# Both value products at the head of the next step, with the transpose of y and its projection behind them

## The edit

On TensorE the first half of the value product of item t-2, at the end of step t, moves to the head of step t+1, directly ahead of the second half, which also moves ahead of the projections of q and k. The transpose of y of an item moves from the end of its step to behind the value products of the next, and its projection stays in that next step. In late steps `p2(., 0)` comes ahead of the value products and of everything else. On ScalarE `copy_yT` moves from the end of a step to behind `copy_u` in the next one.

```diff
--- before.py
+++ after.py
@@ -501,7 +501,7 @@
                         nc.scalar.activation(words, self.zero[0:STACK_ROWS].unsqueeze(1).to_broadcast(
                             [STACK_ROWS, 2, BLK * GT // 2]), ACT.Copy).then_inc(cleared[slot], 1)
 
-                    for t in range(FIRST, B + 3):
+                    for t in range(FIRST, B + 4):
                         for w, offset in ((1, K_AT), (0, Q_AT)):
                             g = at(t, offset + HIGH_AT[w])
                             if g is not None:
@@ -512,10 +512,14 @@
                         late = t - 2 >= LATE
                         if not late and 0 <= t - 3 < B:
                             copy_u(t - 3)
+                        if not late and 0 <= t - 4 < B:
+                            copy_yT(t - 4)
                         if 0 <= t - 2 < B:
                             exp(0, t - 2)
                         if late and 0 <= t - 3 < B:
                             copy_u(t - 3)
+                        if late and 0 <= t - 4 < B:
+                            copy_yT(t - 4)
                         if 0 <= t - 1 < B:
                             copy_nm(t - 1)
                         if 0 <= t - 2 < B:
@@ -524,8 +528,6 @@
                             g = at(t, offset)
                             if g is not None:
                                 piece(g)
-                        if 0 <= t - 3 < B:
-                            copy_yT(t - 3)
                         n = NSLOT * GB // B
                         if l == 0 and t >= 0 and t % GB == 1 and t < B:
                             rows = self.xs[:].rearrange("(c p) d -> p c d", p=P)
@@ -795,6 +797,14 @@
                                                  start=True, stop=True)
                         if l == 1 and t == 0:
                             self.ffn1_weights_pe(pe, TAIL_BANK)
+                        late = t - 2 > LATE
+                        if late and 0 <= t - 2 < B:
+                            p2(t - 2, 0)
+                        if 0 <= t - 3 < B:
+                            pv(t - 3, 0)
+                            pv(t - 3, 1)
+                        if 0 <= t - 4 < B:
+                            transpose_y(t - 4)
                         for w, offset in ((1, K_AT), (0, Q_AT)):
                             for swapped in range(2 if rope else 1):
                                 g = at(t, offset + swapped)
@@ -802,16 +812,11 @@
                                     for back in range(1, GB):
                                         a_free(t - back)
                                     product(w, g, swapped)
-                        late = t - 2 > LATE
-                        if not late and 0 <= t - 3 < B:
-                            pv(t - 3, 1)
-                        if 0 <= t - 2 < B:
+                        if not late and 0 <= t - 2 < B:
                             if t == 2:
                                 pe.wait_ge(s["zeroed"], 3)
                                 pe.wait_ge(s["head_cols"], 16 * (SLOTS - 1))
                             p2(t - 2, 0)
-                        if late and 0 <= t - 3 < B:
-                            pv(t - 3, 1)
                         if 0 <= t - 4 < B:
                             output(t - 4)
                         if 0 <= t < B:
@@ -835,10 +840,6 @@
                         if 0 <= t < B:
                             p1(t, 2)
                             p1(t, 3)
-                        if 0 <= t - 2 < B:
-                            pv(t - 2, 0)
-                        if 0 <= t - 3 < B:
-                            transpose_y(t - 3)
                     if l == 1:
                         self.ffn1_pe(pe, s, B_BANK, A_BANK, P1_BANK, P2_BANK, PV_BANK, TAIL_BANK)
```

## The computation

```python
q = apply_rope(query @ Wq.T); k = apply_rope(key @ Wk.T); v = value @ Wv.T   # 16 heads x 8 channels
scores = einsum('bhqd,bhkd->bhqk', q, k) / sqrt(8)
attn = softmax(scores, axis=-1)
y = einsum('bhqk,bhkd->bhqd', attn, v)
x = x + y.transpose(0, 2, 1, 3).reshape(B, T, C) @ Wo.T
```

## Baseline

| | |
|---|---|
| timed runs, median (lowest to highest) | 725.97 us (724.07 to 729.39) |
| profiled execution: span, which is its time | 724.2 us |
| PE / DVE / ACT / POOL busy | 655.8 / 497.5 / 439.3 / 293.2 us |
| PE busy in 120 to 160 us (attention 0) | 38.8 of 40 us |
| PE busy in 560 to 600 us (attention 1) | 38.0 of 40 us |
| granted TensorE clock, mean | 0.957 |
| L761 (`pv`) on PE, 2048 instructions | 81.3 us busy |

### One profiled run, no edit

The page is one execution under the profiler, slowest core; times in us unless marked ns, Lnnn a source line. Parts: engine busy times, 40 slices in busy tenths (PEclk is TensorE's granted clock), DMA queues, the critical chain, the costliest instruction groups (busy, mean ns, idle before and its releaser), DMA issues. The chain is left out here.

```text
span 724.2 us, 19629 instructions
## 1 busy us (share of the span) xinstructions
PE 655.8 (91%) x6708; PEld 496.3 (69%) x6708; DVE 497.5 (69%) x1423; ACT 439.3 (61%) x756; POOL 293.2 (40%) x476
## 2 busy tenths in 40 slices
PE   5879999999978999999999997927899999997997
PEld 4646766766656777899999997714666766664553
DVE  6778888778862606566667776628799977765862
ACT  5348888888844343455555554516788888883443
POOL 5764545441131377771027600456674322212100
PEclk9989999999998999999999998968999999997999
DMA  7698775556107111332225412686454545300011
GB/s 216 98 130 132 156 131 113 108 102 101 38 16 239 58 56 63 119 116 81 75 77 137 108 57 83 131 121 126 99 100 103 92 79 81 54 2 1 30 43 44
DMA packets 73408, 67.26 MB, mean 93 GB/s; under 512 B 9041, under 2 KB 64226, under 8 KB 73058
## 3 DMA queue, kind: packets, MB, share of 16 engines
q1 hardware_dynamic: 58802, 52.37, 35.3%
q0 software_dynamic: 4096, 8.40, 4.6%
q10 hardware_dynamic: 10416, 5.25, 2.7%
HBM read 22.07 MB, written 16.65 MB: 53 GB/s over the span
## 5 line engine op out<-in xcount | busy, mean ns | idle before, releaser
L609 DVE TENSOR_REDUCE a_negmax<-psum 128x4 f32<-128x512 f32 x256 | 164.2, 684 | 6.9 <-PE psum L729 6.3
L476 ACT ACTIVATE temp<-psum 128x1024 f32<-128x1024 f32 x128 | 131.0, 1024 | 19.0 <-PE psum L747 12.8
L729 PE MATMUL psum<-a_k_stack,a_q_stack 96*128 96x256 bf16 x512 | 83.1, 280 | 8.0 <-DVE a_negmax L609 5.1
L761 PE MATMUL psum<-temp,a_v_st 128*18 128x128 f32 x2048 | 81.3, 276 | 4.3 <-ACT a_q_stack L491 1.1
L1389 PE MATMUL psum<-f_bxT,f_bw 128*128 128x128 f32 x624 | 82.6, 275 | 1.5 <-DVE f_bw L1240 1.5
L1403 PE MATMUL psum<-f_w,f_h 128*128 x624 | 82.3, 275 | 0.0
L407 POOL CAST a_nm_cols<-a_negmax 128x16 bf16<-128x16 f32 x64 | 13.6, 213 | 166.7 <-DVE a_negmax L609 166.5
L964 POOL DMA_INDIRECT xs<-scratch,slots x64 | 62.5, 976 | 44.5 <-DVE slots L1179 25.6
L747 PE MATMUL psum<-a_q_stack,a_k_stack 128*128 128x128 bf16 x1024 | 79.8, 222 | 0.5
L761 PEld LDWEIGHTS psum<-temp,a_v_st 128*18 128x18 f32 x2048 | 46.4, 97 | 45.8 <-issue 39.3
L1389 PEld LDWEIGHTS psum<-f_bxT,f_bw 128*128 128x128 f32 x624 | 75.8, 192 | 1.8 <-ACT f_bxT L1051 1.7
(11 more groups left out here) (195 smaller groups left out, 1204.4 us busy)
## 6 DMA issues: line engine op xcount, KB each, us to landing
a_k_stack<-a_k_parts SPq DMA_DIRECT2D x192, 64.0 KB
a_q_stack<-a_q_parts SPq DMA_DIRECT2D x96, 128.0 KB
xs<-zeros ACTq DMA_DIRECT2D x8, 640.0 KB, 5.1
f_w<-in_f_w SPq DMA_DIRECT2D x18, 256.0 KB, 5.1
scratch<-xs SPq DMA_DIRECT2D x18, 256.0 KB, 3.1
ys<-f_y_out SPq DMA_DIRECT2D x18, 256.0 KB
scratch<-in_ctx SPq DMA_DIRECT2D x16, 256.0 KB, 7.4
x<-in_x SPq DMA_DIRECT2D x8, 256.0 KB, 5.7
```

The source lines that it names most:

```text
L476: nc.scalar.activation(pt[:, unit].rearrange("p a b t -> p (a b t)"), ps[:, bank:bank + 2].rearrange("p a n -> p (a n)"), ACT.Exp, scale=S ...
L609: nc.vector.tensor_reduce(negmax[:, b % 2, :, 2 * unit:2 * unit + 2].rearrange("p n b -> p b n"), ps[:, P1_BANK + unit % 2].rearrange("p ( ...
L729: last = nc.tensor.matmul(ps[:, P1_BANK + unit % 2, 2 * j * P:2 * (j + 1) * P], q_cols(b, blk, STACK_ROWS), k_cols(b, blk, STACK_ROWS, sli ...
L761: last = nc.tensor.matmul(ps[32 * j:32 * j + V_COLS, PV_BANK, bass.ts(half, P)], v_st[:, b % 2, c0:c0 + V_COLS], pt[:, half, par, j], star ...
```

## Forecast, written ahead of the run

TensorE was taken to set the step in both attention stages. 726 us before, plus 11 us of net stall in late steps, plus 1 us in the other steps, gave 738 us, range 727 to 749.

## On the chip

The kernel now needs 2.7% more time.

The changed kernel took 746.16 us (median of 4 runs, 745.96 to 747.13) beside 725.57 us before: ratio 1.0273, 95% interval 1.0241 to 1.0306. It is slower by 20.6 us.

What follows compares the result with a forecast made beforehand.

Steps and rivals of the forecast that it cites:

- its largest term: Late attention steps: stall ahead of the output projection, 0.6 us net of the saving x 18 full steps = 11 us.
- That TensorE sets the step: Both attention stages: TensorE's instructions follow almost without idle time, ScalarE and VectorE behind it; a late step lasts 4.34 us.
- The stall in late steps: TensorE, ready at 1.83 us, waits for the copy of y until 2.55: 0.7 us, 0.6 less the saving.
- the next exponentials start 0.64 us after `p2(., 0)`: ScalarE, late steps: offset of exp(0) from p2 in the old trace, behind the 1.9 us for the copy of u.
- its 18 steps: The full late steps that the prediction charged 0.6 us each, 11 us in all.
- The other steps: The 46 steps besides the late ones: p2(., 0) or a projection covers the copies; about 1 us lost in all.
- The stall of the second value product behind the first: TensorE, the other 46 steps: second product waits 0.25 us for its exponentials, partly paid by saved switch and earlier copies.
- The saving: TensorE goes in and out of the value products once per step instead of twice: an estimated 0.1 us per step.
- The way to the other side: Strongest opposing case: fewer switches, earlier copies of u give -11.5 us over 46 steps, late stall only +5.5 us: 720 us.

## Review

### Why the prediction was right, and which of its terms were too small

The forecast was 738 us, 727 to 749, that is 12 us more than before; 746.16 us were measured, 20.6 more. Its direction and its mechanism came true, its largest term was too small.

**The main cause.** Before the change, ScalarE copied y at the end of a step and TensorE multiplied it by Wo in the next step, so the copy was done in time; only at the end of each attention did TensorE wait for it, 0.37 us. After it, the transpose of y, its copy and the projection stand in one step, close together in TensorE's order. In the late steps, in which no projection of q, k or v lies between them, TensorE waits 0.95 us ahead of each output projection, and a step takes 5.14 us instead of 4.34. Moving the chain of y alone made the kernel 3.3% slower (751.6 us beside 727.21, with late steps of 5.16 us; some 5 us of that stand, in its trace, behind the attentions, where the granted clock was 0.86 instead of 0.91); pairing the value products alone changed nothing (727.47 us, ratio 0.9994, 0.9952 to 1.0036). The change as a whole gave 746.16 us beside 725.57.

**That TensorE sets the step held.** In a late step new idle time on TensorE came back in the length of the step. From start to start, the next instruction now follows the transpose of y after 1.28 us (209.34 to 210.62) where it took 0.17: 1.11 us more. The pair saves 0.12. Another 0.24 us comes back at a place that the prediction did not have: in the program the transpose of the maxima waits for the copy of u of its step. Before the change it began 0.15 us after that copy's end, and the scores ahead of it took 0.67 us from start to start (189.47 to 190.14); now the copy is long done and they take 0.43 (210.95 to 211.38). With 0.05 us of smaller differences that makes the 0.80 us. VectorE and ScalarE kept their busy time (497.5 to 499.7 and 439.3 to 434.1 us).

**The stall in late steps: the mechanism was right, its size too small.** The prediction had a stall of 0.7 us, 0.6 net, in 18 full steps: 11 us. Measured were 0.95 us of idle time (1.11 from start to start) and 0.80 net; 16 steps were full ones and grew by 12.4 us, and the late parts of both attentions by 16.3 us. The step that failed is "the next exponentials start 0.64 us after `p2(., 0)`", taken as holding after the change too. That offset was read from the old trace, where p2 was the wait that ended last. But `exp(0)` overwrites the buffer that the first value product of the item before reads, and waits for that product as well. Before the change the product was done in the previous step. After it, it comes behind p2 at the head, and `exp(0)` starts 1.30 us after p2, released by the value product. The copy of u, which the prediction let start at 1.9 us when the value products are done, starts at 2.22 us, when ScalarE is through with `exp(0)`; the copy of y follows at 2.49 and the projection at 2.82 us instead of 2.55.

**What part of the stall is the order on ScalarE.** With the two copies ahead of `exp(0)` in late steps, the stall was 0.41 us and a late step 4.60 us; the kernel took 735.93 us, 1.4% over the kernel before. So 0.54 of 0.95 us came from two short copies (0.38 and 0.28 us) queued behind exponentials of 1.02 us, and 0.41 us from the round trip from TensorE to ScalarE and back, with the copy of u ahead of that of y. The Trainium skill, "PSUM — Partial Sum Buffer", section "Engine vs sequencer instructions", states that ScalarE's queue is strictly first in, first out. This case's traces agree: the copy of y never started ahead of an `exp(0)` issued before it, though its operand was there 0.6 us earlier (in one late step the transpose ran from 209.34 to 209.67 us, the copy of y began at 210.29).

**The delayed exponentials by themselves cost next to nothing.** With the pair alone `exp(0)` started just as late (1.30 us after p2), and late steps took 4.28 us against 4.34. The projection's operand was copied ahead of it, and what remained, 0.28 us ahead of the transpose of the maxima, was about what the pair saved. The delay becomes expensive when something that TensorE needs in the same step stands behind it.

**The handover was not in the sum.** ScalarE changes to the late order one step ahead of TensorE. In that step of attention 0, 7.00 us long after the change and 5.83 before, `exp(0)` stands ahead of the copies on ScalarE while p2 stands behind the value products on TensorE, and TensorE waits 1.56 us for the copy of y. The handover step added 1.17 us in attention 0 and 0.37 in attention 1, and the last two steps of the two attentions 2.41 us together. The prediction counted nothing beyond its 18 steps.

**The other steps: a small cost, as said, but its size is not measured.** The prediction gave them 1 us in all. The two traces make it 3.8: attention 0 lost 1.24 us ahead of its first copy of u and 2.49 us over the next 18 steps, attention 1 gained 0.80 us, and its end and the last stage lost 0.82. Stretches like these differ by as much without a change: with the copies ahead of the exponentials in late steps the early steps have the same order, and there the first copy of u came at 57.33 us (57.25 before, 58.49 after the change), while the 18 steps behind it took 100.03 us (95.74 and 98.23). The stall of the second value product behind the first is there, 0.21 us a time in steps ahead of the late ones, where 0.25 was said (13 times, 2.8 us, in attention 0 between 60 and 180 us); how much of it is paid back stays open. With the old order put back in late steps alone the kernel still took 735.06 us (ratio 1.0121, 1.0063 to 1.0179), but in its trace some 6 us of extra time lie in the steps around the handovers, 1.5 of them in steps that the changed kernel has too, so this run bounds the rest and does not measure it.

**The saving came out near its estimate.** The estimate was 0.1 us a step for going in and out of the value products once instead of twice, and it named no row as its source. The two halves took 2 x 0.56 us apart and take 1.00 us as a pair (208.34 to 209.34): 0.12 us. With the pair alone 0.15 us more were saved in the scores that had stood ahead of the first half (0.71 to 0.56 us from start to start); in the changed kernel they take 0.66. The Trainium skill, "TensorEngine Tiling (Array Packing)", section "Key Properties", states that changing the tiling mode drains TensorE. The value products use column tiles and their neighbours do not, so the saving is in the direction of one drain less, though no run here parts a drain from the weight loads.

**The way to the other side** (0.25 us gained in each of 46 steps, half the late stall, 720 us) did not come: the pair alone brought nothing that can be measured.

### What to carry to other kernels

In a software pipeline like this one, a small copy on another engine between two instructions of the engine that sets the pace should have a step boundary between them. Pulling both into one step saved nothing here and exposes the round trip (0.41 us here), plus whatever longer instruction stands ahead of the copy on its engine (0.54 us here). When an instruction is moved, go through all that waits for it, buffer reuse too: an offset read from the old trace ("starts 0.64 us after p2") holds only as long as the same wait ends last, and a wait that had long been fulfilled does not show in the old trace at all. A new stall can also make an old wait needless, which gave 0.24 us back here. Steps in which two engines change their order at different times deserve a term of their own in the sum.

### What was not expected of the hardware

Nothing large. From the start of the copy of y on ScalarE (0.28 us) to the start of the projection that reads it took 0.32 to 0.34 us in every kernel, wherever TensorE waited over 0.2 us for it (210.29 to 210.62 after the change; 186.07 to 186.40 with the copies first; 212.46 to 212.79 at the end of attention 0 before the change). Beyond the copy itself that is some 0.05 us, a small part of the stall of 0.95 us; the copies' place in ScalarE's order made 0.54 of it.
